# Counting the second edge list with sources as weights, and four smaller changes of order, in a kernel of four graph layers

### Which function is being tuned?

```python
# first list: src, dst, 20000 edges among the 625 nodes (used by L0_gnn, L1_gnn, L2_gnn, L3_gnn)
# second list: 32768 edges drawn from 0..2047, used by L1_ffn. Sources over 624 are clamped to 624
# (a gather clamps), and edges whose destination is over 624 are dropped (a segment sum drops them).
a = jax.nn.leaky_relu(a1[src] + a2[dst], ALPHA)                       # L0_gnn, for each edge
edge_feat = _mlp(jnp.concatenate([hs, hd], axis=1), ...)
...
e = jax.nn.leaky_relu(a_src[src] + a_dst[dst], negative_slope=0.2)    # L1_ffn: attention over list 2
e_max = jax.ops.segment_max(e, dst, num_segments=M)
ee = jnp.exp(e - e_max[dst])
denom = jax.ops.segment_sum(ee, dst, num_segments=M)
agg = jax.ops.segment_sum(h[src] * (ee / denom[dst])[:, :, None], dst, num_segments=M)
scores = ...                                                         # layer norm, mean of heads
topk_s, topk_i = jax.lax.top_k(scores, 2)                            # gates of 4 experts
out = out + g[..., None] * (gelu(x @ W1[ei] + b1[ei]) @ W2[ei] + b2[ei])
```

### What does the change do?

Five things change. (1) The second list is counted with the one-hot of sources as the weights (five blocks of 125) and the one-hot of destinations as the stream, and each round streams its own span of destinations (NEAR2) instead of whole blocks of 125 weights by 625 columns; 13 rounds in place of 15. Edges of the 104 sorted ones that fall out of their round's span are appended to the general list, which runs over all its 360 tiles if any edge of it is left, and its ids are decoded only then. The matrix C2 now comes out transposed, and its users change places with those of C2T. (2) In the gather the spreading of the next indices is issued ahead of a chunk's gather matmuls. (3) In the edge MLP the turn of step k-2 is issued after the first matmuls of step k, instead of the turn of step k-1 at the end of step k; two more steps are written out ahead of the loop. (4) In the attention over the second list the multiplications by the counts of heads 0 and 1 move from GpSimd to VectorE. (5) In expert layers 1 and 2 (the gated ones) the first two up matmul groups are issued before the gate rows, whose PSUM banks move to 4 to 7.

```diff
-ROUNDS = 15
+ROUNDS = 13
 TOP = 8 * ROUNDS
-def usual_node_tiles2(r):
-    lo = (375, 250, 125, 125)[r // 8] if r < 32 else 0
-    hi = 625 if r < 40 else 500 if r < 64 else 375 if r < 80 else 250 if r < 104 else 125
-    return list(range(lo // P, hi // P))
+NEAR2 = [(400, 625), (324, 616), (244, 592), (168, 556), (64, 500), (12, 468), (0, 412), (0, 372), (0, 324), (0, 280),
+         (0, 220), (0, 176), (0, 120)]
+NREST = NT2 + TOP
...
-            for h in range(2):
-                pool.wait_ge(S["gat_exp"], h + 1)
-                zh = big[0:P, h, :].rearrange("p (j n) -> p j n", j=J)
-                g.tensor_tensor(zh, zh, C2T[:], ALU.mult).then_inc(S["gat_mul_pool"], 1)
...
-                    s.copy(blocks(grow[:, e, :]), wide(0)).then_inc(S["gr_act"], 1)
+                    s.copy(blocks(grow[:, e, :]), wide(6)).then_inc(S["gr_act"], 1)
             def hidden(n, func):
                 base, T = FFN_BASE[n], FFN_TILES[n]
@@ -535,6 +530,8 @@
                 def body(i, first):
                     for u in range(4):
                         t = base + 4 * i + u
+                        if first and u == 2 and n in (1, 2):
+                            gate_rows(n, 4 * n - 4)
...
+            def count2(t, u, near, ready="onehot_ready", used="onehot_used"):
+                pe.wait_ge(S[ready], t + 1)
+                n0, n1 = near
+                for m in range(J):
+                    w = onehot[:, u, 0, m * P:m * P + P]
+                    if n0 < 500:
+                        e = min(n1, 500)
+                        ins = mm(PS[0:P, m, n0:e], w, onehot[:, u, 1, n0:e], start=False, stop=False,
+                                 skip_group_check=True)
+                    if n1 > 500:
+                        o = max(n0, 500)
+                        b, c = (5, m * P) if m < 4 else (6, 0)
+                        ins = mm(PS[0:P, b, c + o - 500:c + n1 - 500], w, onehot[:, u, 1, o:n1], start=False, stop=False,
+                                 skip_group_check=True)
+                ins.then_inc(S[used], 1)
             with pe.If(none_left < 1):
-                with pe.Fori(0, NT2 // 4) as i:
+                with pe.Fori(0, NREST // 4) as i:
                     for u in range(4):
-                        count(4 * i + u, u, 128, range(J), "rest_onehot", "rest_used")
-            with pe.If(even2 > 0):
-                for r in range(0, TOP, 8):
-                    with pe.Fori(r // 4, r // 4 + 2) as i:
-                        for u in range(4):
-                            count(4 * i + u, u, 128, usual_node_tiles2(r))
-            with pe.Else():
-                with pe.Fori(0, TOP // 4) as i:
+                        count2(4 * i + u, u, (0, N), "rest_onehot", "rest_used")
+            for r, near in enumerate(NEAR2):
+                with pe.Fori(2 * r, 2 * r + 2) as i:
                     for u in range(4):
-                        count(4 * i + u, u, 128, range(J))
+                        count2(4 * i + u, u, near)
...
+                    if not (isinstance(i, int) and i == 19):
+                        id_rows(t + 2, u, False)
                     pe.wait_ge(S["ids_onehot"], t + 1)
                     if not (isinstance(t, int) and t < 2):
                         pe.wait_ge(S["gT_sb"], t - 1)
@@ -813,8 +821,6 @@
                         ins = mm(PS[:, u, 0:500], tab16[:, sd, j, :],
                                  onehotT[:, u, sd, j, :], start=(n == 0), stop=(n == len(sides) - 1))
                     ins.then_inc(S["gathered"], 1)
-                    if not (isinstance(i, int) and i == 19):
-                        id_rows(t + 2, u, False)
...
+                if not first:
+                    edge_turn(k - 2, isinstance(k, int) and k == 2)
                 edge_up(k, b, 1, first)
                 if not (first and b == 0):
                     edge_down(k - 1, 1 - b, first)
@@ -888,15 +896,16 @@
                 if not last:
                     edge_transpose(k + 1, 1 - b, first and b == 0)
                 edge_up(k, b, 3, first)
-                if not (first and b == 0):
-                    edge_turn(k - 1, first)
             loop_a(0, 0, True, False)
             loop_a(1, 1, True, False)
-            with pe.Fori(1, 4) as i:
+            loop_a(2, 0, False, False)
+            loop_a(3, 1, False, False)
+            with pe.Fori(2, 4) as i:
                 loop_a(2 * i, 0, False, False)
                 loop_a(2 * i + 1, 1, False, False)
             loop_a(8, 0, False, False)
             loop_a(9, 1, False, True)
+            edge_turn(8, False)
...
                 for e in range(E):
+                    if e == 1:
+                        pe.wait_ge(S["gt_sb"], n + 1)
                     if e >= 2:
                         pe.wait_ge(S["gr_dve" if e % 2 else "gr_act"], done // 2 + e // 2)
-                    spread(2 * (e % 2), lambda j: gate[:, j, e:e + 1].to_broadcast([P, 128]), 128, S["gr_psum"])
+                    spread(6 - 2 * (e % 2), lambda j: gate[:, j, e:e + 1].to_broadcast([P, 128]), 128, S["gr_psum"])
                 k = E + done
                 pe.wait_ge(S["gr_dve"], k // 2)
                 pe.wait_ge(S["gr_act"], k // 2)
-                pe.wait_ge(S["gt_sb"], n + 1)
...
+                        elif n < 3 and first and u == 0:
+                            pass
...
+                elif n < 3:
+                    up(0, 0, True)
+                    up(0, 1, True)
+                    gate_rows(n, 4 * n - 4)
...
-                pe.wait_ge(S["gat_mul_pool" if h < 2 else "gat_mul"], h % 2 + 1)
+                pe.wait_ge(S["gat_mul"], h + 1)
...
-            decode(id2, top)
-            decode(rest2, key)
+            decode(id2, top, link)
+            s_in, s_lt = scr2[:, 0, :], scr2[:, 1, :]
+            link(v.tensor_tensor(s_in, id2[:, 1, :], bounds2[:, 0, :], ALU.is_lt))
+            link(v.tensor_tensor(s_lt, id2[:, 1, :], bounds2[:, 1, :], ALU.is_ge))
+            link(v.tensor_tensor(s_in, s_in, s_lt, ALU.max))
+            link(v.scalar_tensor_tensor(out=s_lt, in0=id2[:, 1, :], scalar=1.0, in1=s_in, op0=ALU.add, op1=ALU.mult))
+            v.tensor_scalar(rest2[:, 1, NT2:NREST], s_lt, -1.0, None, ALU.add)
+            v.tensor_copy(rest2[:, 0, NT2:NREST], id2[:, 0, :])
             link(v.tensor_reduce(usual[:, 1:2], key, AX, ALU.max))
-            link(v.tensor_scalar(usual[:, 1:2], usual[:, 1:2], 0.0, None, ALU.is_lt))
-            s_ge, s_lt = scr2[:, 0, 0:TOP], scr2[:, 1, 0:TOP]
-            link(v.tensor_tensor(s_ge, id2[:, 1, :], bounds2[:, 0, :], ALU.is_ge))
-            link(v.tensor_scalar(s_lt, id2[:, 1, :], 0.0, None, ALU.is_lt))
-            link(v.tensor_tensor(s_ge, s_ge, s_lt, ALU.max))
-            link(v.tensor_tensor(s_lt, id2[:, 1, :], bounds2[:, 1, :], ALU.is_lt))
-            link(v.tensor_tensor(s_ge, s_ge, s_lt, ALU.mult))
-            v.tensor_reduce(usual[:, 2:3], s_ge, AX, ALU.min).then_inc(S["usual_ready"], 1)
+            link(v.tensor_reduce(s_in[:, 0:1], rest2[:, 1, NT2:NREST], AX, ALU.max))
+            link(v.tensor_tensor(usual[:, 1:2], usual[:, 1:2], s_in[:, 0:1], ALU.max))
+            v.tensor_scalar(usual[:, 1:2], usual[:, 1:2], 0.0, None, ALU.is_lt).then_inc(S["usual_ready"], 1)
...
+                decode(rest2[:, :, 0:NT2], key, rest_made)
...
+            def near_onehots(t, u, near, wait):
+                if wait is not None:
+                    dve.wait_ge(S["onehot_used"], wait)
+                n0, n1 = near
+                v.tensor_scalar(onehot[:, u, 0, 0:N], node_iota[:], id2[:, 0, ds(t, 1)], None, ALU.is_equal)
+                v.tensor_scalar(onehot[:, u, 1, n0:n1], node_iota[:, n0:n1], id2[:, 1, ds(t, 1)], None, ALU.is_equal
+                                ).then_inc(S["onehot_ready"], 1)
             def ids2_onehots(g0, g1):
-                with dve.Fori(g0, g1) as i:
-                    for u in range(4):
-                        onehots(id2, 4 * i + u, u, 128, (0, 1), 4 * i + u - 3)
-            for u in range(4):
-                onehots(id2, u, u, 128, (0, 1), None)
-            ids2_onehots(1, 5)
+                for r in range(g0, g1):
+                    if r == 0:
+                        for u in range(8):
+                            near_onehots(u, u % 4, NEAR2[r], u - 3 if u > 3 else None)
+                    else:
+                        with dve.Fori(2 * r, 2 * r + 2) as i:
+                            for u in range(4):
+                                near_onehots(4 * i + u, u, NEAR2[r], 4 * i + u - 3)
+            ids2_onehots(0, 2)
...
                 edge_relu(k, b, 0, first)
-                if not (first and b == 0) and not (isinstance(k, int) and k == 1):
+                edge_relu(k, b, 1, first)
+                if not first:
                     edge_add(k - 2)
-                edge_relu(k, b, 1, first)
                 edge_relu(k, b, 2, first)
...
-            link(v.tensor_scalar(z(3), C2[:], 0.0, ABSENT, ALU.is_equal, ALU.mult))
```

(64 more changed lines are left out.)

20 lines of the change are left out of this document (8 added, 12 removed).

### Where does the old version spend its time?

The page is one execution under the profiler, slowest core; times in us unless marked ns, Lnnn a source line. Parts: engine busy times, 40 slices in busy tenths (PEclk is TensorE's granted clock), DMA queues, the critical chain, the costliest instruction groups (busy, mean ns, idle before and its releaser), DMA issues.

```text
span 1302.4 us, 16475 instructions
## 1 busy us (share of the span) xinstructions
PE 1034.0 (79%) x5239; PEld 703.3 (54%) x5239; DVE 689.3 (53%) x1856; ACT 323.8 (25%) x509; POOL 36.8 (3%) x42
## 2 busy tenths in 40 slices
PE   2699799788687999789768657797766469999677
PEld 1477445344333677567555543676535357777455
DVE  6767889777745677740231496313674531111361
ACT  0000000265454344311110033212674112111110
POOL 5000000000000000000000031000000000000100
PEclk9999899899999899979979769898788769999778
DMA  7000000000000000001100000021000001122001
GB/s 251 6 1 1 1 1 0 1 1 0 1 1 0 1 1 1 2 25 57 49 0 1 1 1 1 25 59 46 1 1 1 1 1 57 59 62 64 17 17 36
DMA packets 13758, 27.53 MB, mean 21 GB/s; under 512 B 1540, under 2 KB 3808, under 8 KB 13320
## 3 DMA queue, kind: packets, MB, share of 16 engines
q1 hardware_dynamic: 13704, 26.80, 6.8%
HBM read 26.15 MB, written 0.64 MB: 21 GB/s over the span
## 4 chain that ended last, share of the span: by engine, by line
PE 66%; DVE 23%; ACT 5%; issue 3%; DMA 1%; DVEq 1%; SPq 0%; ACTq 0%
PE PS L1000 12%; PE PS L1026 12%; PE PS L741 8%; PE PS L928 6%; DVE hid_all L1392 3%; PE PS L813 3%; DVE big L1509 2%; PE PS L721 2%; PE PS L1082 2%; PE PS L744 2%; PE PS L715 2%; PE PS L917 2%; PE PS L1198 2%; ACT big L437 1%; PE PS L864 1%
## 5 line engine op out<-in xcount | busy, mean ns | idle before, releaser
L741 PE MATMUL PS<-hid_all 128*125 128x500 bf16 (+1 forms) x544 | 173.5, 399 | 9.8 <-DVE hid_all L1392 9.0
L1000 PE MATMUL PS<-XT,wtile 128*128 128x500 f32 (+1 forms) x576 | 167.8, 435 | 2.6 <-DVE big L1655 1.8
L1026 PE MATMUL PS<-wtile,hid_all 128*125 128x256 f32 x720 | 167.5, 380 | 0.6 <-ACT hid_all L544 0.6
L1392 DVE TENSOR_SCALAR hid_all<-node_iota,id 128x625 bf16<-128x625 f16 (+3 forms) x560 | 151.3, 354 | 31.1 <-PE PS L744 24.7
L1026 PEld LDWEIGHTS PS<-wtile,hid_all 128*125 128x125 f32 x720 | 129.7, 188 | 19.2 <-ACT hid_all L544 0.9
L1000 PEld LDWEIGHTS PS<-XT,wtile 128*128 128x128 f32 x576 | 98.9, 193 | 74.9 <-issue 68.0
L1669 DVE TENSOR_TENSOR hid_all<-hid_all,big 128x625 f32<-128x625 f32 x48 | 39.0, 812 | 162.1 <-ACT hid_all L544 162.1
L744 PE MATMUL PS<-hid_all 128*125 128x125 bf16 (+1 forms) x544 | 121.7, 224 | 0.0
L544 ACT ACTIVATE hid_all<-PS,cols 128x625 f32<-128x625 f32 x72 | 56.3, 784 | 255.0 <-PE PS L1000 188.0
L741 PEld LDWEIGHTS PS<-hid_all 128*125 128x125 bf16 (+1 forms) x544 | 75.9, 140 | 78.9 <-DVE hid_all L1392 45.9
L928 PE MATMUL PS<-big 125*125 125x257 f32 x384 | 108.1, 392 | 0.1
(11 more groups left out here) (378 smaller groups left out, 1323.8 us busy)
## 6 DMA issues: line engine op xcount, KB each, us to landing
wtile<-in_wffn SPq DMA_DIRECT2D x72, 256.0 KB, 2.6
rows<-in_rows SPq DMA_DIRECT2D x1, 1728.5 KB, 16.0
wmat<-in_wmat SPq DMA_DIRECT2D x1, 1483.0 KB, 14.0
rows<-in_rows SPq DMA_DIRECT2D x1, 1300.0 KB, 15.9
X<-in_x SPq DMA_DIRECT2D x1, 625.0 KB
out_x<-X SPq DMA_DIRECT2D x1, 625.0 KB
wout<-in_wout SPq DMA_DIRECT2D x1, 512.0 KB, 17.2
big<-in_idxrow SPq DMA_DIRECT2D x2, 156.2 KB
```

The source lines that it names most:

```text
L741: mm(PS[0:P, m, 0:500], w, onehot[0:rows_, u, 0, 0:500], start=False, stop=False, skip_group_check=True)
L1000: ins = mm(wide(2 * (u % 2))[:, c0:c1, :], wtile[:, u, h * 128:h * 128 + 128], XT[:, h, c0 * P:c1 * P], start=(h == 0), stop=(h == 1 and n ...
L1026: ins = mm(yv(j), src[:, u % 2, j * P:j * P + P], wtile[:, u, 256:512], start=first and j % 2 == 0, stop=False, skip_group_check=True)
L1392: ins = v.tensor_scalar(onehot[0:rows_, u, sd, n0:n1], node_iota[0:rows_, n0:n1], ids[0:rows_, sd, ds(t, 1)], None, ALU.is_equal)
```

### How long did it take before?

| what | value |
|---|---|
| time, median of 3 runs | 1305.9 us (1298.35 to 1309.92) |
| profiled execution, its own time | 1304.15 us |
| span of the profiled execution | 1302.4 us |
| TensorE busy / VectorE busy / ScalarE busy / GpSimd busy | 1034.0 / 689.3 / 323.8 / 36.8 us |
| chain of work that ended last, by engine | PE 66%, DVE 23%, ACT 5%, issue 3% |
| start, 0 to 44 us: PE busy / DVE busy | 7.14 / 29.79 us |
| one sorting round (8 largest, then replaced): two operations | 430 and 410 ns, 15 of each |
| count of the first list, 162 to 240 us: PE busy / DVE busy / granted clock | 76.53 / 73.19 us / 0.98 |
| edge MLP, 359 to 420 us: PE busy / DVE busy / ACT busy | 51.86 / 28.30 / 31.23 us |
| attention over the second list, 743 to 809 us: PE busy / DVE busy / granted clock | 46.01 / 55.49 us / 0.77 |
| gates of the second expert layer, 809 to 828 us: PE busy / granted clock | 8.78 us / 0.73 |
| on the chain right after those gate rows, from 827.97 us: 16 first matmuls of that expert layer | 4.51 us |

### What did the forecast say?

TensorE was taken to pace the old count, with VectorE bounding the new early and late rounds and TensorE the middle. Stage gains summed to 55.5 us, discounted to 52, giving 1254 us, range 1236 to 1278.

### Did it help?

Faster: a run takes 4.0% less time than it did.

The changed kernel takes 1252.22 us (1251.72 to 1253.29, 4 runs) where the kernel before takes 1305.86 us. The ratio is 0.9597, with a 95% interval of 0.9553 to 0.9641: 4.0% faster. The profiled execution has a span of 1251.6 us beside 1302.4 us. Beside the first four experiments two slow runs of the kernel before took 2665.18 and 3576.04 us, for a reason that is not known, and they are left out of every median and ratio here.

What follows compares the result with a forecast made beforehand.

Steps and rivals of the forecast that it cites:

- the gather: Gather stage: VectorE's 25.8 us wait for the cast can go, shrinking 100 us to about 88: 10 us less.
- the edge MLP: Edge MLP: TensorE waits 5.6 us for the copy before each turn; about 5 us go.
- the start: Serial start: two sorting rounds and four decoding operations leave it, 2.5 us less.
- the attention: Attention, heads 0 and 1: GpSimd holds up VectorE; moving the multiplications gains 13 less 7, 6 us.
- the count of the second list: Second-list count: VectorE sets early and late rounds, TensorE the middle; 90 us in place of 115, 25 us less.
- The two gated expert layers: Two expert layers: the first up matmuls, 4.51 us on the chain in one, move into idle time: 7 us.
- The discount of 3.5 us: Whole kernel: sum of 55.5 us gained discounted to 52, since neighbouring stages may take some back.
- The strongest way to the other side: Second-list count: one edge left over makes the general path's 360 tiles run, about 545 us more; slower given 0.04.

Runs made afterwards that it cites:

- the first four experiments: Changed kernel with edge order put back, 1243.4 us; kernel before with edge order alone, 1316.62, gather order alone, 1291.16, or second-list change alone, 1274.23.

### Why was the prediction right, and where it was wrong?

The forecast was 1254 us with a range of 1236 to 1278, and the kernel took 1252.2. The sum was right, but two of its terms were not: the gather gained 9 us more than forecast, and the edge MLP lost 11.6 us where a gain of 5 was forecast. Two smaller terms, the start and the attention, gained 4 us more than forecast. That these misses nearly cancelled is luck; the path through the edge MLP was wrong.

The main cause of the faster kernel is the count of the second list. With that part alone on the kernel before, the time fell to 0.9745 of it (0.9688 to 0.9801), about 33 us (26 to 41). The traces account for 26 to 29 of them: 22 to 25 us in the count stage, which took 112 to 115 us and then 90.3, and 4.3 us in the start. The forecast was 90 us for the stage and 25 us for the gain, by two bounds: TensorE's columns in the middle rounds, VectorE's one-hots in the early and late ones. For the middle rounds that picture holds. For the early ones it does not: there VectorE made a pair of one-hots every 0.48 to 0.55 us whenever a buffer was free, and TensorE took 0.58 us for a tile of the first round and 0.68 for one of the second. TensorE set the pace in the first ten of the thirteen rounds. It was busy for 82.05 of the 90.3 us and waited 8.2 us, nearly all of it at four places where VectorE did other work between rounds; in the kernel before it was busy for 107 of 115, so the gain is TensorE's work and not a wait. With every span widened to whole blocks of 125 nodes, 33,040 columns more, the stage took 9.4 us longer and the kernel 1260.95 us, where the same reckoning had given 15.

Neither price was right. A column cost 0.42 ns in long matmuls (1.055 us for five of 500 columns), not 0.485. But spans that cross column 500 are cut in two, so a tile of the first four rounds needs ten short matmuls in place of five, and over the whole stage TensorE was busy for 82.05 us where the forecast had 78. VectorE was put at 80 us and was busy for 72, and its pairs came every 0.48 us at best, less than their two durations added up (0.65 us), as one operation starts before the other's end. A dearer TensorE and a cheaper VectorE together gave the forecast's 90 us, and that it came out so exactly is luck too.

The start was forecast to lose 2.5 us and lost 4.3. Two sorting rounds take about 1 us each, and four decoding operations on the whole list, 0.29 to 0.43 us each, went with them; the forecast left 0.5 us for those. About 1 us of the 4.3 is not accounted for.

The gather was forecast to gain 10 us. It gained 19: with its new order alone the stretch up to the end of the gather went from 111.9 to 92.8 us, and the kernel to 0.9897 of the time before (0.9842 to 0.9952). The mechanism was right, VectorE no longer waits for the cast; the size was wrong, for three reasons. The forecast read a window of 100 us, put 88 in its place and called it 10 us where its own numbers give 12; the stage was 103 us long, which is 3 more; and TensorE's busy 83.48 us, taken as a floor with a reserve on it, was none, since the stage took 83.2 us in all, 4.8 less than the 88. A matmul's recorded time is longer than its distance to the next (385 and 211 ns for 500 columns here), so each wait adds a tail to the busy time: the same 484 matmuls show 83.87 us busy in 103 us and 80.49 in 83.2. A chunk of 500 edges went from 2.36 us on average to 1.93 with TensorE busy throughout. The count of matmuls times their distance would have told more.

The edge MLP is the step that failed. In it TensorE turns a small result of each step (eight small matmuls), and the change moved this turn from the end of a step to behind the first matmuls of a later one. The forecast said that TensorE waits 5.6 us, over ten steps, for the copy before the turn and that 5 us of it go. That wait did go down, to 1.5 us, but the stage went from 59.3 to 70.9 us. With the new order alone on the kernel before, the time rose to 1.0062 of it (1.0028 to 1.0096), and with the order put back in the changed kernel it fell from 1252.2 to 1243.4 us (ratio to the kernel before 0.952, 0.9474 to 0.9566). The turn of about 1 us had stood in a stretch in which TensorE had to wait anyway, for ScalarE's cast of the next step's input. In the new order that wait is empty, 1.5 to 1.65 us in each step, and the turn lies behind it, between the first and the second matmuls of the step, so that a step takes 6.26 to 6.43 us in place of 5.64. To this a lower granted clock is added: in two steps of the kernel with the new order alone, with windows of about 3 us at 0.57 and 0.69 of full clock, the 16 matmuls of the down projection took 3.27 and 2.65 us in place of 1.82. The order costs 9.3 us between traces whose stage begins alike; the other 2.3 us of the 11.6 are a lower clock at the start of the stage, which kernels of both orders and both gathers show. I read one row, the wait ahead of the turn, and did not ask what TensorE waits for right after the turn. The chain of waits of the kernel before answers that: the turn there ends at 387.30 us, the cast at 387.16, and the next matmuls start at 387.41.

The attention was forecast to gain 6 us, 13 less 7. It gained 8.4 in the trace, and 7 us by the medians with that part alone (1301.63 us beside 1308.85, ratio 0.9952, 0.9924 to 0.998). The operation on 125x5 elements went from 6.69 to 0.17 us once GpSimd was silent. The 2 us that the forecast lacks are ten small matmuls that used to stand on the chain of waits for 2.08 us and now run while VectorE multiplies.

The two gated expert layers were forecast to gain 7 us, and the traces show 2.7 and 5.1. In both, the first down matmuls start 1.84 us after the last gate row in place of 5.4, which is 3.6 us. The gate rows themselves took 6.9 us in place of 6.2 in the one layer and 9.3 in place of 10.6 in the other, where the first matmuls now fill a wait of TensorE of 5.45 us ahead of the gates. No run takes this part alone, so it rests on the two traces.

The discount of 3.5 us for what neighbouring stages take back was near what happened, about 4 us in all: 2.3 us at the start of the edge MLP, which are told above within its 11.6, and about 2 us in the last graph layer, whose stretch up to the last normalisation took 27.6 us in place of 25.5 at a lower granted clock. The kernels with one part of the change each (the edge order, the gather, the count or the attention) had 25.5 us there, the changed kernel with the edge order put back 24.8, and the one with widened spans 27.6. What brings the lower clock there stays open.

The strongest way to the other side, an edge that falls out of its span, did not happen: the general path does not run in any of these traces.

### What carries over to other kernels?

Before work is moved away from a wait, look at both of its ends: what it waits for, and what the engine would wait for in its place if the work were gone. Work that fills a wait for another engine cost nothing here, and an operation that "waits 0.5 us" was the filling of a wait of 1.65 us. A small operation that lasts as long as a large one on another engine is a sign of something shared, and moving the large one to the held-up engine can win even when it adds work there. And take a stage's floor from the spacing of back-to-back matmuls, not from their summed busy time.

### What did the runs show of the hardware that was not expected?

TensorE's granted clock fell within a stage that never left it idle for long. With the old order, behind its first steps, it stood at 1.00 (2.4 GHz), and the 16 matmuls took 1.82 us in every step; TensorE waited 0.50 us ahead of the turn and no longer at the cast. With the new order, and one wait of 1.5 to 1.65 us in each step of 6.3 to 6.4 us, it was at 1.00 in most steps, and single stretches of about 3 us show 0.57 to 0.69, a mix of the two levels of 1.2 and 2.4 GHz. Behind the first down projection it fell in two steps of each of the three kernels with the new order, and in none of the five with the old one. That the longer waits bring this is likely from the three and five traces, but no run varies the wait alone. The windows of the changed kernel show such a fall and the recovery behind it:

```profile
339.00:342.10 3.10, 3.10 (x18) 0.68 (x18) 0.81 (x2) 0.59 (x1) 0.00 (x0) 0.61 0.00 0
342.10:346.70 4.60, 2.95 (x24) 1.72 (x28) 2.00 (x3) 2.60 (x5) 0.00 (x0) 1.00 0.00 0
```

At the start of the edge MLP TensorE has had little to do for 7 to 8 us (0.60 us busy of 6.8 in the kernel before) while VectorE works, and its clock is at 0.50 (1.2 GHz). The first down projection of 16 matmuls took 1.82 us in three of the eight traces, and 2.38, 2.54, 2.90, 2.93 and 3.03 in the others. Two of these kernels are the same program up to there, the kernel before at 1.82 us and the one with the attention's change alone at 2.54. So when the clock comes back differs from one execution to the next, and a stage can differ by 2 us with nothing changed in it.
